# Mixture of experts: the router scatters whole rows to expert slots, and the experts load them contiguously

## What was changed

- Before the routing, while the first feed-forward stage runs, eight DMAs write a blank row to each of the 16,384 slots of `slot_rows` in DRAM. A row has 577 numbers (2308 bytes): 512 normed values, a token number, 64 weights; the blank one has zeros and a token number that is out of bounds.
- `route` goes in groups of four tiles, with its loops unrolled. Each of the 192 indirect DMAs now scatters 128 whole rows to their slots; `xrows` and the slot table are gone. Three groups of rows are buffered. The small operation that GpSimd did ahead of each tile's scatters (`pool_carry`) is gone, in the experts too.
- `slot_tokens` is gone, and its barrier.
- `experts` loads the 256 rows of an expert with one plain DMA on the sync queue, up to four experts ahead, with the weights. Token number and weight are read from the row. GpSimd issues the adds alone, from three buffers instead of two; they still wait for those of the expert before.

```diff
+        blank, blank_made, blanked = st.sb("blank", [P, ROW]), st.sem("blank_made"), st.sem("blanked")
...
+            sp.wait_ge(blank_made, 2)
+            for c in range(8):
+                src = bass.AP(tensor=blank[:, :].tensor, offset=blank[:, :].offset, ap=[list(blank[:, :].ap[0]), [0, MOE_SLOTS // P // 8], [1, ROW]])
+                sp.dma_start(rows[c * MOE_SLOTS // 8:(c + 1) * MOE_SLOTS // 8, :].rearrange("(p q) a -> p q a", p=P), src).then_inc(blanked, 16)
+            sp.wait_ge(blanked, 16 * 8)
...
+            nc.gpsimd.memset(blank[:, :], 0.0).then_inc(blank_made, 1)
+            pool.wait_ge(blank_made, 1)
+            nc.gpsimd.memset(blank[:, L:L + 1], float(SKIPPED)).then_inc(blank_made, 1)
...
+ROW = L + 1 + E1
+RG = 4
+NRG = NT // RG
+XR = 3
...
-            sp.wait_ge(S["none_done"], 4)
-            sp.dma_start(table[:, :].rearrange("(e c) a -> e c a", c=CAP), none[:, :, :]).then_inc(S["cleared"], 16)
...
-                    sp.dma_start(xrows[bass.ds(n * P, P), :], xn[:, slot, :]).then_inc(row_out[slot], 16)
...
+            for n in range(NT):
+                sp.wait_ge(S["x_done"], n + 1)
+                sp.dma_start(out[n * P:(n + 1) * P, :], at(X, n)).then_inc(S["x_out"], 16)
...
-            def scatter(slot, i):
-                pool.wait_ge(S["target_ready"], 2 * i + slot + 1)
-                pool_carry(nc, pool, pad, carried, 2 * i + slot)
-                for k in range(TOPK):
-                    nc.gpsimd.indirect_dma_start(out=table[:, :], out_offset=bass.IndirectOffsetOnAxis(ap=target[:, slot, k:k + 1], axis=0),
-                                                 in_=entry[:, slot, k, :], in_offset=None, bounds_check=MOE_SLOTS - 1,
-                                                 oob_is_err=False).then_inc(scattered[slot], 16)
...
+            for g in range(NRG):
+                pool.wait_ge(S["target_ready"], g + 1)
+                for i in range(RG):
+                    for k in range(TOPK):
+                        nc.gpsimd.indirect_dma_start(out=rows[:, :], out_offset=bass.IndirectOffsetOnAxis(ap=target[:, g % XR, i, k:k + 1], axis=0),
+                                                     in_=xr[:, g % XR, i, :], in_offset=None, bounds_check=MOE_SLOTS - 1,
+                                                     oob_is_err=False).then_inc(scattered[g % XR], 16)
+            for slot in range(XR):
+                pool.wait_ge(scattered[slot], 16 * TOPK * RG * ((NRG - slot + XR - 1) // XR))
...
+            def normed(g):
+                wait(act, scattered[g % XR], 16 * TOPK * RG * (g // XR))
+                wait(act, S["t_done"], LT * (g - XR + 1))
+                for i in range(RG):
+                    n = RG * g + i
+                    nc.scalar.activation(xr[:, g % XR, i, 0:L], at(X, n), ACT.Identity, scale=rstd[:, n:n + 1],
+                                         bias=shift[:, n:n + 1]).then_inc(S["xn_done"], 1)
+
+            def turned(g):
+                wait(act, S["up_done"], g - 1)
+                for k in range(LT):
+                    act.wait_ge(S["t_done"], LT * g + k + 1)
+                    nc.scalar.copy(xT[:, g % 2, k, :], pt[k % 2][:, :]).then_inc(S["t_out"], 1)
+
...
+            def transposes(g):
+                pe.wait_ge(S["xn_done"], RG * (g + 1))
+                    wait(pe, S["t_out"], LT * g + k - 1)
+                    for i in range(RG):
+                        mm = nc.tensor.transpose(pt[k % 2][:, i * P:(i + 1) * P], xr[:, g % XR, i, k * P:(k + 1) * P], ident[:, :])
+                    mm.then_inc(S["t_done"], 1)
+
+            def scores(g):
+                pe.wait_ge(S["t_out"], LT * (g + 1))
+                wait(pe, S["e_done"], g)
+                for i in range(RG):
+                    for k in range(LT):
+                        mm = nc.tensor.matmul(pz[:, i, :], xT[:, g % 2, k, i * P:(i + 1) * P], wg[:, k, :], start=(k == 0), stop=(k == LT - 1))
+                mm.then_inc(S["z_done"], 1)
...
+            def places(g):
...
+            transposes(0)
+            scores(0)
+            up(0)
+            for g in range(NRG):
+                places(g)
+                if g + 1 < NRG:
+                    transposes(g + 1)
+                    scores(g + 1)
+                down(g)
+                if g + 1 < NRG:
+                    up(g + 1)
...
+            def weights(g):
+                for i in range(RG):
+                    ins = v.scalar_tensor_tensor(sm[:, i, :], s[:, i, 0:E1], 1.0, M[:, i, :], ALU.mult, ALU.mult, accum_out=ws[:, i:i + 1])
+                ch.step(ins)
+                for i in range(RG):
+                    v.tensor_scalar(xr[:, g % XR, i, L + 1:ROW], sm[:, i, :], ws[:, i:i + 1], 0.5, ALU.mult, ALU.mult)
+                    v.tensor_scalar(xr[:, g % XR, i, L:L + 1], token[:, :], float(P * (RG * g + i)), None, ALU.add)
+
+            def targets(g):
+                dve.wait_ge(S["place_done"], g + 1)
+                v.tensor_tensor(place[:, :, :], pp[:, :, :], base[:, :].rearrange("p (a e) -> p a e", a=1).broadcast_to([P, RG, E1]), ALU.add)
+                ch.step(v.scalar_tensor_tensor(key[:, :, :], pp[:, :, :], float(CAP), M[:, :, :], ALU.is_lt, ALU.mult))
+                for i in range(RG):
+                    ins = v.tensor_tensor(before[:, :], before[:, :], M[:, i, :], ALU.add)
+                    if i < RG - 1:
+                        ch.step(ins)
+                v.tensor_tensor(key[:, :, :], key[:, :, :], place[:, :, :], ALU.mult).then_inc(S["key_done"], 1)
+                dve.wait_ge(S["key_done"], g + 1)
                 carry()
+                for i in range(RG):
+                    ins = v.max(k8[:, i, :], key[:, i, :])
+                wait(dve, scattered[g % XR], 16 * TOPK * RG * (g // XR))
+                ch.step(v.tensor_scalar(far[:, :, :], k8[:, :, 0:TOPK], 0.0, float(SKIPPED), ALU.is_equal, ALU.mult))
+                v.scalar_tensor_tensor(target[:, g % XR, :, :], k8[:, :, 0:TOPK], -1.0, far[:, :, :], ALU.add, ALU.add).then_inc(S["target_ready"], 1)
+
+            def back(g):
+                for i in range(RG):
+                    n = RG * g + i
+                    dve.wait_ge(S["o_done"], n + 1)
+                    v.scalar_tensor_tensor(at(X, n), po[i % 2][:, :], 0.5, at(X, n), ALU.mult, ALU.add).then_inc(S["x_done"], 1)
+
+            for g in range(NRG):
+                chosen(g)
+                shared(g)
+                weights(g)
+                targets(g)
+                back(g)
...
-def slot_tokens(nc, table, ids, half_weight, ident):
...
-            nc.vector.tensor_copy(ids[:, 0:P], pi[:, 0, :])
-            nc.vector.tensor_scalar(half_weight[:, :], pi[:, 1, :], 0.5, None, ALU.mult)
...
+def experts(nc, wup, wdown, rows, acc, ident):
+
+    XB, YB = 4, 3
...
+        x_loaded, w_loaded, added = st.sems("x_loaded", XB), st.sems("w_loaded", XB), st.sems("added", YB)
...
+            for e in range(E1):
+                s = e % XB
+                for j in range(ST):
+                    wait(sp, d_out[j], e - XB + 1)
+                wait(sp, S["iy_done"], e - XB + 1)
+                sp.dma_start(xg[:, s, :, :], rows[e * CAP:(e + 1) * CAP, :].rearrange("(j p) l -> p j l", p=P)).then_inc(x_loaded[s], 16)
+                sp.dma_start(wu[:, s, :, :], wup[e].rearrange("(k p) h -> p k h", p=P)).then_inc(w_loaded[s], 16)
+                sp.dma_start(wd[:, s, :], wdown[e]).then_inc(w_loaded[s], 16)
...
-            def gather(e, s, c):
-                pool.wait_ge(S["ix_done"], e + 1)
-                pool.wait_ge(S["t_done"], e + 1)
-                pool_carry(nc, pool, pad, carried, c)
-                for j in range(ST):
-                    nc.gpsimd.indirect_dma_start(out=xg[:, s, j, :], out_offset=None, in_=xrows[:, :],
-                                                 in_offset=bass.IndirectOffsetOnAxis(ap=ix[:, s, j:j + 1], axis=0)).then_inc(gathered[s], 16)
...
+            for e in range(E1):
+                s = e % YB
                 pool.wait_ge(S["iy_done"], e + 1)
                 for j in range(ST):
-                    pool.wait_ge(d_out[j], 4 + e + 1)
-                if type(e) is not int or e > 0:
-                    pool.wait_ge(added[1 - s], 32 * (i + s))
-                pool_carry(nc, pool, pad, carried, c)
+                    pool.wait_ge(d_out[j], e + 1)
+                if e > 0:
+                    pool.wait_ge(added[(e - 1) % YB], 16 * ST * ((e - 1) // YB + 1))
                 for j in range(ST):
                     nc.gpsimd.indirect_dma_start(out=acc[:, :], out_offset=bass.IndirectOffsetOnAxis(ap=iy[:, s, j:j + 1], axis=0),
                                                  in_=y[:, s, j, :], in_offset=None, bounds_check=NT * P - 1, oob_is_err=False,
                                                  compute_op=ALU.add).then_inc(added[s], 16)
...
+                wait(act, added[e % YB], 16 * ST * (e // YB))
+                nc.scalar.activation(y[:, e % YB, 0, :], pd[ST * (e % 2)][:, :], ACT.Identity,
```

(209 more changed lines are left out.)

253 lines of the change are left out of this document (49 added, 204 removed).

## The computation

```python
def _L1_ffn_ref(x, w_gate, w_shared_up, w_shared_down, w_up, w_down):   # x: layer-normed, N = 4096 tokens
    su = x_flat @ w_shared_up
    y_s, g_s = jnp.split(su, 2, axis=-1)
    shared = jax.nn.silu(g_s) * y_s @ w_shared_down
    scores = jax.nn.sigmoid(x_flat @ w_gate)                            # E = 64 experts
    _, topk_idx = jax.lax.top_k(scores, TOPK)                           # TOPK = 6
    w = jnp.take_along_axis(scores, topk_idx, axis=-1)
    w = w / w.sum(-1, keepdims=True) * ROUTE_SCALE
    flat_e = topk_idx.reshape(-1)
    pos = ...                                                           # running count of the tokens of each expert
    valid = pos < CAP                                                   # CAP = 256 slots for each expert, later tokens dropped
    x_disp = jnp.zeros((E, CAP, C)).at[flat_e, pos].set(x_flat[token_ids], mode='drop')
    up = jnp.einsum('ecd,edh->ech', x_disp, w_up)
    g_r, v_r = jnp.split(up, 2, axis=-1)
    out_r = jnp.einsum('ech,ehd->ecd', jax.nn.silu(g_r) * v_r, w_down)
    y_ts = jnp.where(valid[:, None], out_r[flat_e, pos_c], 0.0)
    routed = (y_ts.reshape(N, TOPK, C) * w[:, :, None]).sum(axis=1)
    return (shared + routed).reshape(B, T, C)
```

## Where the time went without the edit

| | |
|---|---|
| time, median of 3 runs | 3464.03 us (3457.46 to 3479.57) |
| profiled execution: time, span | 3467.93 us, 3466.2 us |
| busy share of the span | TensorE 79%, VectorE 64%, ScalarE 34%, GpSimd 36% |
| GpSimd, routing: scatters | x192, 187.8 us |
| GpSimd, experts: gathers; adds | x128, 127.2 us; x128, 204.4 us |
| routing, 2660 to 2890 us: DMA | 65 to 69 GB/s, busy share 0.20 to 0.26 |
| experts, 3000 to 3400 us: DMA | 172 GB/s, busy share 0.83 to 0.85 |
| first feed-forward stage: DMA, slices of 86.7 us | 0 to 4 GB/s in five of them |

### Its profile

One profiled execution on the slowest core, in us unless ns is written; L12 is line 12 of the kernel. 1 busy time (PEld: TensorE's weight loads), 2 busy tenths in 40 slices (PEclk: granted clock), 3 DMA queues, 4 the chain that ended last, 5 costly groups with the idle time before them and its releaser, 6 DMA issues. The chain is left out here.

```text
span 3466.2 us, 49610 instructions
## 1 busy us (share of the span) xinstructions
PE 2728.9 (79%) x13814; PEld 1401.5 (40%) x13814; DVE 2209.8 (64%) x5103; ACT 1179.6 (34%) x1589; POOL 1259.3 (36%) x1338
## 2 busy tenths in 40 slices
PE   5888885278888728999999999999986774777776
PEld 4555553233333302333334343333334553444444
DVE  7899996678888657666556565656633884323232
ACT  5211112633333303555444444444452221211121
POOL 0566661034434313111111111111102775666666
PEclk6899996589999958999999999999998887878787
DMA  5100003200000034443343433333302212888886
GB/s 182 35 18 18 21 18 130 112 4 0 0 0 0 14 65 83 76 71 62 63 70 66 76 62 63 62 63 62 56 1 46 67 67 68 179 169 173 172 177 126
DMA packets 199318, 242.56 MB, mean 70 GB/s; under 512 B 29325, under 2 KB 138125, under 8 KB 198672
## 3 DMA queue, kind: packets, MB, share of 16 engines
q1 hardware_dynamic: 164368, 176.63, 22.7%
q0 software_dynamic: 34816, 64.17, 10.2%
HBM read 166.40 MB, written 76.69 MB: 70 GB/s over the span
## 5 line engine op out<-in xcount | busy, mean ns | idle before, releaser
L1181 DVE TENSOR_REDUCE att_mx<-att_pm 128x1 f32<-128x512 f32 x1024 | 639.7, 683 | 231.1 <-PE att_pm L1351 225.9
L1249 ACT ACTIVATE att_pT<-att_pex 128x1024 f32<-128x1024 f32 x512 | 520.4, 1025 | 498.8 <-PE att_pex L1377 497.1
L1214 POOL TENSOR_TENSOR att_prt<-att_qf,att_prt 128x512 bf16<-128x512 f32 x64 | 73.9, 1155 | 1006.3 <-ACT att_prt L1242 1006.3
L1351 PE MATMUL att_pm<-att_ks,att_qs 96*128 96x512 bf16 x1024 | 370.0, 402 | 82.3 <-DVE att_mx L1181 55.2
L339 PE MATMUL ssm_y<-ssm_kv,ssm_strip 128*128 128x320 f32 x1280 | 373.4, 442 | 64.7 <-DVEq L386 36.9
L1377 PE MATMUL att_pex<-att_qs,att_ks 99*128 99x512 bf16 x1024 | 312.9, 388 | 10.4 <-ACT att_pT L1249 7.4
L339 PEld LDWEIGHTS ssm_y<-ssm_kv,ssm_strip 128*128 128x128 f32 x1280 | 235.3, 191 | 202.6 <-issue 93.5
L1364 PE MATMUL att_pav<-att_pT,att_va 128*32 128x512 f32 x2048 | 255.2, 617 | 17.7 <-issue 17.7
L372 DVE TENSOR_REDUCE qT<-ssm_terms 128x1024 f32 (+1 forms) x128 | 257.0, 2009 | 0.0
L1351 PEld LDWEIGHTS att_pm<-att_ks,att_qs 96*128 96x128 bf16 x1024 | 92.1, 99 | 397.9 <-DVE att_mx L1181 255.2
L1742 POOL DMA_INDIRECT out<-moe_y,moe_iy x128 | 204.4, 1597 | 57.0 <-issue 56.1
(11 more groups left out here) (269 smaller groups left out, 4624.3 us busy)
## 6 DMA issues: line engine op xcount, KB each, us to landing
qk_parts<-att_prt SPq DMA_DIRECT2D x64, 384.0 KB, 2.5
att_qs<-qk_parts SPq DMA_DIRECT2D x192, 128.0 KB, 4.3
att_ks<-qk_parts SPq DMA_DIRECT2D x192, 128.0 KB, 7.3
moe_wu<-in_L_ffn_w_up SPq DMA_DIRECT2D x64, 256.0 KB, 3.3
tin_xin<-in_x SPq DMA_DIRECT2D x16, 512.0 KB, 3.5
tin_cin<-in_ctx SPq DMA_DIRECT2D x16, 512.0 KB, 4.3
ssm_strip<-kpad SPq DMA_DIRECT2D x32, 256.0 KB, 3.1
tout_xin<-in_x SPq DMA_DIRECT2D x16, 512.0 KB, 3.5
```

The costliest lines, as they stand in the source:

```text
L1181: nc.vector.tensor_reduce(mx[:, c:c + 1], pm[c % 2][:, :], AX.X, ALU.max).then_inc(S["mx_out"], 1)
L1249: nc.scalar.activation(pT[:, u % 2, h, :, :], pex[h % 2][:, :, :], ACT.Exp, scale=SCALE).then_inc(S["ex_out"], 1)
L1351: nc.tensor.matmul(pm[c % 2][:, :], qs[0:KS, s, j, q * P:(q + 1) * P], ks[0:KS, s, j, :], start=True, stop=True).then_inc(S["mx_mm"], 1)
```

## On the chip

New time over old: 1.0177, so slower.

| | before | after |
|---|---|---|
| time, median | 3464.90 us (3457.46 to 3479.57) | 3532.47 us (3521.56 to 3535.42) |
| ratio, 95% interval | | 1.0177 [1.0153, 1.0202] |
| profiled execution: time, span | 3467.93, 3466.2 us | 3521.56, 3519.9 us |

The account below looks back on a forecast made before the run. The prediction took GpSimd to bound both changed stages: scatter issue in routing, a ring of accumulating adds in the experts. From 3464 us, plus 22 for routing, minus 12 for the slot table, minus 51 for experts: 3423 us, range 3365 to 3490.

Parts of the forecast that it names:

- The gathers fall inside this landing: Experts: the gathers' issue lies within the 4.02 us landing of the second add, so removing it alone gains little.
- The experts give 0.8 us each, 51 us in all: Experts: dropping the carry instruction and its gap, 0.78 us, and perhaps part of the landing, saves 51 us over 64 experts.
- The prediction's floor of 7.3 us: Experts: contiguous loads keep DMA traffic as high as before, so one expert won't go far below 7.3 us.
- The issue of the scatters hardly changes: Routing: 192 scatters of 2308-byte rows cost GpSimd about as much as 8-byte ones, 978 ns each.
- The way to slower that the prediction named: Routing: long-row scatters cost 1.6 us instead of 978 ns, 119 us more, giving 3542 us; slower overall had chance 0.19.
- Routing grows by 22 us: Routing: a later first scatter, 12 us, and new row traffic in the early groups, 10 us, lengthen it by about 22 us.
- 12 of them until the first scatter: Routing: the first scatter waits for four tiles instead of one, estimated at 12 us.
- 10 for early groups that move too slowly: Routing: early groups drop few rows; their 7.1 MB needs 38 us against 30 us of issue, so 10 us were added.
- The slot table's stage gives 12 us back: Between routing and experts: the stage goes, and 12 of GpSimd's 13.7 us of idling are counted back.
- The blank rows cost nothing: First feed-forward stage: 38 MB of blank rows are written while it moves almost nothing, at no cost.

## Looking back

### Why the prediction was wrong

The main cause: the kernel went from 3464.90 to 3532.47 us because the experts hang on a chain of accumulating adds, each waiting for the landing of the one before, and the change sends an expert's loads off in the very moment in which that landing lets the next add go. The distance of the adds, from one expert's first add to the next one's, rose from 8.33 to 9.49 us, 63.6 us from the first expert's add to the last one's. The rows come from another queue and hold the adds up all the same. With the same rows issued behind the adds, in GpSimd's queue, the distance was 8.43 us and the kernel took 3474.17 us, 1.002 of before. With only the moment of the loads moved, to the end of an earlier down projection, it was 8.60 us and the kernel took 3480.81 us in one execution.

Point by point:

- *"The gathers fall inside this landing, so removing their issue is worth little by itself"*: right. GpSimd's busy time in 310 us of the experts fell from 208.65 to 100.33 us, and nothing came of it; it idled instead.
- *The experts give 0.8 us each, 51 us in all: the carry, GpSimd's small operation ahead of the adds, with the gap behind it, 0.78 us, "and perhaps part of the landing, less the gap that the add keeps"*: this is the step that failed, in both its parts. The gap that the add keeps is all of it: without the carry an add starts 0.77 us after ScalarE has answered the landing. And the landing came later instead of earlier: the prediction counted nothing for the moment at which the new loads leave. From the end of the second add's issue to the next add passed 4.83 us before and 6.10 us after. The gathers had been issued behind the adds of their queue. The plain loads wait for a buffer that ScalarE and VectorE free when an add has landed, so they leave together with the next add, 961 KB beside about 0.5 MB. Where their wait was moved to the down projection, those that left at least 3.9 us after the first add's start were followed by a wait of 4.64 us, those that left at 3.2 to 3.6 us by one of 5.99 us, in the same trace. The rows themselves took 4.3 us to land when they left with the add and 6.0 us there, so the two hinder each other. The Trainium skill states that they share engines, on its page "DMA: Bandwidth & Descriptors", in the section "SWDGE vs HWDGE vs iDMA", under "Issuing engines are not separate DMA queues": DMAs started by different engines end up on the same 16 DMA engines and interleave. The 4.3 against 6.0 us agree; which of the two loses how much is not stated there.
- *The size of that term*: even undisturbed it could not have been had. With no rows loaded from the fifth expert on, full adds at the end, with no load in flight, came every 7.97 us in the mean (7.80 to 8.15): 3.38 us of issue and 4.58 us until the next. Against 8.33 us that leaves about 0.4 us for each expert, some 23 us. The prediction's floor of 7.3 us rested on the DMA traffic; the chain has a floor of its own.
- *The issue of the scatters hardly changes*: right, 975 against 978 ns. The way to slower that the prediction named, long rows that cost GpSimd the 1.6 us of an add, 119 us in all, did not come about; the kernel became slower by another way.
- *Routing grows by 22 us, 12 of them until the first scatter and 10 for early groups that move too slowly*: it grew by 11.8 us, 7.3 until the first scatter and 4.5 from there to the last. In the traces of the four experiments, with the same routing code and against the same trace of before, it grew by 12 to 17 us: 7.5 to 12.9 until the first scatter, 4.4 to 4.8 from there. So the first term was about right, and the second twice too large. The early groups moved more than was counted on: GpSimd's queue carried 14.18 MB in the first 65 us at a busy share of 0.56, 391 GB/s while busy, where 184 GB/s had been read from the experts' gathers and adds.
- *The slot table's stage gives 12 us back*: 12.5 us, from the last scatter's issue to the first add.
- *The blank rows cost nothing*: so it is. They were issued from 699 to 802 us, and the feed-forward stage's quantizations run from 724.8 to 1194.5 us, as long as before (722.7 to 1192.4).

So the term of the experts had the wrong sign, +63.6 us in place of -51; the others were right or, in routing, about 10 us too large. What is not settled is how the 16 engines divide their time between an add and a load in flight; only the outcome was measured. Letting the loads wait for a down projection gives back 0.89 of the 1.16 us, issuing the rows in GpSimd's queue behind the adds 1.06, so the moment is most of it; whether the queue matters beyond the moment was not separated. For rows that start at multiples of 512 bytes there is no measurement; the same 2308-byte rows at 8.43 us leave little for their form to explain.

### What to carry to other kernels

When a stage hangs on a chain of transfers that wait for each other, ask of every other load what lets it go: if it is the same landing, it meets the next link of the chain, and a different queue doesn't keep it out of the way. Issue such loads behind the link, or let them wait for something in the middle of the period, and look in the trace where they then fall: here the next link started 1.35 us later when the loads left around the end of the link's issue than when they left half a microsecond behind it. And before crediting a removed operation, find the floor of the chain by itself, and see whether what stood in the removed operation's place is still waited for: here the floor was 8.0 us of 8.3, and the 0.78 us of the carry stayed as 0.77 us of answer to the landing.

### What the runs showed of the hardware

- An indirect DMA costs GpSimd the same for 8-byte and 2308-byte rows (978 and 975 ns for 128 rows); an accumulating one costs 1541 to 1597 ns.
- Two accumulating DMAs of 128 rows of 2 KB, issued one after the other and waited for, repeat every 7.8 to 8.2 us with nothing else in flight; the last experts, with 94 to 104 rows in the two, every 5.7 to 5.9 us.
- An add that waits for a landing started 0.77 us after ScalarE had answered the same landing.
- A load of 577 KB from the sync queue that left within 0.1 us of the first add's start took 4.3 us to land, and the next add started 6.10 us after the second's issue had ended; one that left from 3.9 us on took 6.3 us, and the next add started after 4.64 us.
- Scatters of 2308-byte rows and plain stores together moved 251 GB/s over 65 us at a busy share of 0.65, more than the 172 GB/s of the experts' mix of gathers, loads and adds at a busy share of 0.85.
